# Four feed-forward layers: fp32 products replaced by three fp32r products of high and low parts

### Which function is being tuned?

```python
def _layer(x, p):
    ln1w, ln1b, aw, ab, pw, pb, ln2w, ln2b, fw, fb, mw, mb = p
    x = x + _attention(_layernorm(x, ln1w, ln1b), aw, ab, pw, pb)
    h = _layernorm(x, ln2w, ln2b)
    h = jax.nn.gelu(h @ fw + fb, approximate=False) @ mw + mb      # fw 256 x 1024, mw 1024 x 256
    return x + h
```

### Which lines change?

The eight weight blocks are split in place into a high part rounded to fp32r and the rest: GpSimd does this for each layer once the weights have landed (`ffn_pool`), the high parts in `w1[1]` and `w2[1]`, the low parts over the raw weights. ScalarE and VectorE round one half each of `hT`, and VectorE subtracts to get its low part. ScalarE writes Gelu into two buffers in `hn`; VectorE copies each block to fp32r and subtracts (`ffn_dve_split`). TensorE makes high times high, low times high and high times low, all fp32r, into the same bank. The four bias matmuls now stand together ahead of the second product.

```diff
--- before.py
+++ after.py
@@ -108,6 +108,7 @@
                                           offset=scratch_at + 4 * ROUNDED_AT)
         w_all = nc.alloc_sbuf_tensor_at("w_all", [P, 4 * K2 * 1024], F32, offset=w_at)
         wp_rounded = nc.alloc_sbuf_tensor_at("wp_rounded", [P, 2 * 4 * K2 * D], F32R, offset=wp_at)
+        w_rounded = nc.alloc_sbuf_tensor_at("w_rounded", [P, 4 * K2 * 1024], F32R, offset=w_at)
         hT_rounded = nc.alloc_sbuf_tensor_at("hT_rounded", [P, K2 * N], F32R, offset=hT_at)
         ps = ctx.enter_context(nc.psum_tensor("ps", [P, 8, CHUNK], F32))
 
@@ -232,31 +233,78 @@
             for dst, src in (first, second, third):
                 sp.dma_start(dst, src).then_inc(ffn_w[par], 16)
 
-        def ffn_pe(pe, loads, c, h0, hidden, b2row):
-
+        ffn_split, ffn_x_hi, ffn_x_lo, ffn_hid = (sem("ffn_" + n) for n in ("weights_split", "x_high", "x_low",
+                                                                           "hidden_split"))
+        W1N = K2 * 1024
+        ffn_w1 = {"lo": w_rounded[:, 0:W1N].rearrange("p (k n) -> p k n", k=K2),
+                  "hi": w_rounded[:, W1N:2 * W1N].rearrange("p (k n) -> p k n", k=K2)}
+        ffn_w2 = {"lo": w_rounded[:, 2 * W1N:3 * W1N].rearrange("p (k n) -> p k n", k=8),
+                  "hi": w_rounded[:, 3 * W1N:4 * W1N].rearrange("p (k n) -> p k n", k=8)}
+        hid_hi, hid_lo, fx_hi, fx_lo = carve((8, N), (8, N), (K2, N), (K2, N), memory=rounded)
+        ffn_h, ffn_x = {"hi": hid_hi, "lo": hid_lo}, {"hi": fx_hi, "lo": fx_lo}
+        ffn_raw = hn[:, :, :].rearrange("p t d -> p (t d)").rearrange("p (a n) -> p a n", a=2)
+
+        def ffn_pool(pool, l):
+
+            if l:
+                pool.wait_ge(y_psum, 4 * l + 4)
+            pool.wait_ge(ffn_w[0], 48 * l + 48)
+            for k in range(K2):
+                pool.tensor_copy(ffn_w1["hi"][:, k, :], w1[0][:, k, :])
+            for a in (0, 4):
+                pool.tensor_copy(ffn_w2["hi"][:, a:a + 4, :], w2[0][:, a:a + 4, :])
+            pool.drain()
+            for k in range(K2):
+                pool.tensor_tensor(ffn_w1["lo"][:, k, :], w1[0][:, k, :], own(ffn_w1["hi"])[:, k, :], ALU.subtract)
+            for a in (0, 4):
+                ins = pool.tensor_tensor(ffn_w2["lo"][:, a:a + 4, :], w2[0][:, a:a + 4, :],
+                                         own(ffn_w2["hi"])[:, a:a + 4, :], ALU.subtract)
+            ins.then_inc(ffn_split, 1)
+
+        def ffn_pe(pe, l, c, h0, b2row):
             nh = 8
-            pe.wait_ge(ffn_w[0], 48 * loads)
+            terms = (("hi", "hi"), ("lo", "hi"), ("hi", "lo"))
+            pe.wait_ge(ffn_split, l + 1)
+            pe.wait_ge(ffn_x_hi, 2 * l + 2)
             for j in range(nh):
                 if j >= 4:
                     pe.wait_ge(hid_ready, h0 + j - 3)
-                for k in range(K2):
-                    ins = pe.matmul(bank(j % 4), w1[0][:, k, j * P:(j + 1) * P], hT[:, k, :], start=(k == 0),
-                                    stop=(k == K2 - 1))
+                for n, (i, x_) in enumerate(terms):
+                    if j == 0 and n == 2:
+                        pe.wait_ge(ffn_x_lo, l + 1)
+                    for k in range(K2):
+                        ins = pe.matmul(bank(j % 4), ffn_w1[i][:, k, j * P:(j + 1) * P], ffn_x[x_][:, k, :],
+                                        start=(n == 0 and k == 0), stop=(n == 2 and k == K2 - 1))
                 ins.then_inc(hid_psum, 1)
+            for t in range(T):
+                pe.matmul(bank(4 + t, D), one_row, b2row, start=True, stop=False)
             for m in range(nh):
-                pe.wait_ge(hid_ready, h0 + m + 1)
+                pe.wait_ge(ffn_hid, 8 * l + m + 1)
                 for t in range(T):
-                    if m == 0:
-                        pe.matmul(bank(4 + t, D), one_row, b2row, start=True, stop=False)
-                    ins = pe.matmul(bank(4 + t, D), hidden[:, m, t * P:(t + 1) * P], w2[0][:, m, :], start=False,
-                                    stop=(m == nh - 1))
+                    for n, (i, h_) in enumerate(terms):
+                        ins = pe.matmul(bank(4 + t, D), ffn_h[h_][:, m, t * P:(t + 1) * P], ffn_w2[i][:, m, :],
+                                        start=False, stop=(m == nh - 1 and n == 2))
                     if m == nh - 1:
                         ins.then_inc(y_psum, 1)
 
-        def ffn_act(act, h0, func, bias, hidden):
+        def ffn_act(act, l, h0, func, bias):
+            act.activation(ffn_x["hi"][:, 0, :], hT[:, 0, :], ACT.Copy).then_inc(ffn_x_hi, 1)
             for j in range(8):
                 act.wait_ge(hid_psum, h0 + j + 1)
-                act.activation(hidden[:, j, :], bank(j % 4), func, bias=bias(j)).then_inc(hid_ready, 1)
+                if j >= 2:
+                    act.wait_ge(ffn_hid, 8 * l + j - 1)
+                act.activation(ffn_raw[:, j % 2, :], bank(j % 4), func, bias=bias(j)).then_inc(hid_ready, 1)
+
+        def ffn_dve_split(dve, l, h0):
+            dve.tensor_copy(ffn_x["hi"][:, 1, :], hT[:, 1, :]).then_inc(ffn_x_hi, 1)
+            dve.wait_ge(ffn_x_hi, 2 * l + 2)
+            dve.tensor_tensor(ffn_x["lo"], hT[:, :, :], own(ffn_x["hi"]), ALU.subtract).then_inc(ffn_x_lo, 1)
+            for j in range(8):
+                dve.wait_ge(hid_ready, h0 + j + 1)
+                dve.tensor_copy(ffn_h["hi"][:, j, :], ffn_raw[:, j % 2, :])
+                dve.drain()
+                dve.tensor_tensor(ffn_h["lo"][:, j, :], ffn_raw[:, j % 2, :], own(ffn_h["hi"])[:, j, :], ALU.subtract)\
+                    .then_inc(ffn_hid, 1)
 
         def ffn_dve(dve, c, acc):
             for t in range(T):
@@ -1744,7 +1792,6 @@
                     carve((K2, W3), (K2, D), (W3,), (K2, D), (T, W3), (T, W3), (T, W3), (T, W3), (T, self.W),
                           *[(T, D)] * 9, (K2, N), (K2, N), ends=ends)
                 self.buffers, self.c, self.cT, self.zT = more[0:5], more[5:9], more[9], more[10]
-                self.hidden = scratch[:, 4096:4096 + 8 * N].rearrange("p (a b) -> p a b", a=8)
 
             def component(self, part, i, h=None):
 
@@ -2583,6 +2630,8 @@
             pool.memset(ln_mv[:, :, :], 0.0)
             pool.drain().then_inc(ones_ready, 1)
             first.pool(pool)
+            for l in range(LAYERS):
+                ffn_pool(pool, l)
             cross1.pool(pool, CROSS1)
             self1.pool(pool, SELF1)
             cross2.pool(pool, CROSS2)
@@ -2607,8 +2656,7 @@
                 quat.pe(pe, 4 * l + (QUAT + 1), l)
                 ln(4 * l + (QUAT + 2), 2 * l + 4)
                 pe.wait_ge(stage_done, 4 * l + (QUAT + 3))
-                ffn_pe(pe, l + 1, l + 1, 8 * l, quat.hidden,
-                       rows[0:1, ds(l * D + row_at["mproj_b"][0], D)])
+                ffn_pe(pe, l, l + 1, 8 * l, rows[0:1, ds(l * D + row_at["mproj_b"][0], D)])
             for i, (norm_at, stage_at, stage) in enumerate(later_stages):
                 ln(norm_at, NL + i)
                 stage.pe(pe, stage_at)
@@ -2628,7 +2676,7 @@
                 ln_act(act, 4 * l + (QUAT + 2), 2 * l + 4, lambda k: dcol("ln2_w", l * 2 + k),
                        lambda k: dcol("ln2_b", l * 2 + k), then=ACT.Gelu)
                 act.wait_ge(stage_done, 4 * l + (QUAT + 3))
-                ffn_act(act, 8 * l, ACT.Gelu, lambda j: dcol("fc_b", l * 8 + j), quat.hidden)
+                ffn_act(act, l, 8 * l, ACT.Gelu, lambda j: dcol("fc_b", l * 8 + j))
             for i, (norm_at, stage_at, stage) in enumerate(later_stages):
                 ln_act(act, norm_at, NL + i)
                 stage.act(act, stage_at)
@@ -2653,6 +2701,7 @@
                 ln_dve(dve, 4 * l + (QUAT + 2), 2 * l + 4, x0, hn, lambda k: dcol("ln2_w", l * 2 + k),
                        lambda k: dcol("ln2_b", l * 2 + k))
                 dve.wait_ge(stage_done, 4 * l + (QUAT + 3))
+                ffn_dve_split(dve, l, 8 * l)
                 ffn_dve(dve, l + 1, x0)
                 dve.drain().then_inc(stage_done, 1)
             dve.tensor_tensor(x[:, :, :], x[:, :, :], x0[:, :, :], ALU.add)
```

### Where does the old version spend its time?

How to read it: one execution, slowest core, us unless ns; L and a number is a source line. 1 busy time by engine, 2 the same in 40 slices (tenths; PEclk the granted TensorE clock), 3 DMA queues, 4 the chain that set the end, 5 groups by cost and what they waited for, 6 DMA issues and landing times.

```text
span 2752.8 us, 47877 instructions
## 1 busy us (share of the span) xinstructions
PE 2480.7 (90%) x19374; PEld 1866.2 (68%) x19374; DVE 1490.6 (54%) x3039; ACT 1104.0 (40%) x1831; POOL 626.8 (23%) x754
## 2 busy tenths in 40 slices
PE   6999999978898888779989999979998999999678
PEld 3778888645455467458767777757996778777445
DVE  5665564263552646457766555546666555455342
ACT  3333333232322322333255656534443555555421
POOL 1121111000000000110156565500004555555000
PEclk9999999989899889889999999988999999999779
DMA  3000000011001011022110010011211100000232
GB/s 124 25 25 25 25 25 31 19 65 53 22 31 53 0 46 58 24 85 92 48 49 26 29 46 26 2 62 62 92 47 49 49 26 26 26 26 2 84 108 100
DMA packets 74641, 124.72 MB, mean 45 GB/s; under 512 B 5653, under 2 KB 56119, under 8 KB 74424
## 3 DMA queue, kind: packets, MB, share of 16 engines
q1 hardware_dynamic: 74424, 121.66, 13.1%
HBM read 121.12 MB, written 0.52 MB: 44 GB/s over the span
## 4 chain that ended last, share of the span: by engine, by line
PE 74%; DVE 14%; ACT 4%; issue 2%; DVEq 2%; POOL 2%; POOLq 1%; DMA 1%; SPq 0%; ACTq 0%
PE ps L365 8%; PE ps L1417 7%; PE ps L874 7%; PE ps L380 6%; PE ps L1394 5%; PE ps L892 4%; PE ps L859 4%; PE ps L822 3%; PE ps L860 3%; PE ps L843 3%; PE ps L243 2%; PE ps L251 2%; PE ps L1788 2%; PE ps L1405 1%; DVE w_all L1194 1%
## 5 line engine op out<-in xcount | busy, mean ns | idle before, releaser
L1186 DVE TENSOR_REDUCE scratch<-ps 128x1 f32<-128x512 f32 (+1 forms) x512 | 270.5, 570 | 168.9 <-PE ps L860 168.7
L874 PE MATMUL ps<-consts,w_all 128*128 128x128 f32 (+1 forms) x1664 | 278.8, 281 | 38.4 <-DVE w_all L1194 23.4
L1125 ACT ACTIVATE w_all<-ps 128x512 f32<-128x512 f32 x256 | 153.5, 600 | 339.1 <-PE ps L874 339.1
L1130 ACT ACTIVATE w_all<-ps,scratch 128x512 f32<-128x512 f32 (+1 forms) x384 | 257.5, 708 | 6.5 <-DVE scratch L1188 6.5
L874 PEld LDWEIGHTS ps<-consts,w_all 128*128 128x128 f32 (+1 forms) x1664 | 195.5, 140 | 87.1 <-issue 33.3
L365 PE MATMUL ps<-rounded 128*128 128x512 f32 x984 | 240.2, 403 | 7.7 <-issue 5.3
L1194 DVE COPY w_all<-ps 128x512 f32<-128x512 f32 (+1 forms) x256 | 125.2, 489 | 215.7 <-PE ps L874 215.4
L1011 POOL TENSOR_TENSOR rounded<-w_all,rounded 64x512 fp32r<-64x512 f32 x240 | 231.9, 966 | 25.3 <-issue 1.3
L365 PEld LDWEIGHTS ps<-rounded 128*128 128x128 f32 x984 | 189.0, 195 | 51.1 <-DVE rounded L519 5.8
L1417 PE MATMUL ps<-scratch 128*128 128x256 f32 (+2 forms) x896 | 205.4, 383 | 0.0
L859 PE MATMUL ps<-rounded,hT_rounded 128*128 128x512 f32 (+1 forms) x512 | 202.0, 394 | 2.9 <-ACT scratch L1104 2.8
(11 more groups left out here) (369 smaller groups left out, 4158.0 us busy)
## 6 DMA issues: line engine op xcount, KB each, us to landing
scratch<-in_ctxT SPq DMA_DIRECT2D x32, 801.0 KB, 5.7
w<-in_w_l SPq DMA_DIRECT2D x16, 1024.0 KB, 7.6
scratch<-in_ctx SPq DMA_DIRECT2D x24, 512.0 KB, 5.6
w<-in_w_l SPq DMA_DIRECT2D x16, 512.0 KB, 4.2
w<-in_w_l SPq DMA_DIRECT2D x27, 256.0 KB, 3.2
scratch<-in_w_l SPq DMA_DIRECT2D x6, 1024.0 KB, 13.2
w<-in_fc_w SPq DMA_DIRECT2D x8, 512.0 KB, 4.7
w<-in_mproj_w SPq DMA_DIRECT2D x4, 1024.0 KB, 7.7
```

Of the source, the lines that this page charges most:

```text
L874: ins = pe.transpose(ps[0:n, 4, i * P:(i + 1) * P], self.p[J % 2][:, kt * P:kt * P + n], ident)
L1130: act.activation(self.p[J % 2][:, a:z], ps[:, 0:4, :].rearrange("p a b -> p (a b)")[:, a:z], ACT.Exp, bias=self.st[:, J % 2:J % 2 + 1]).th ...
L1186: dve.tensor_reduce(part[:, c:c + 1], bank(c, self.WIDTHS[c]), AX.X, ALU.max)
```

### How fast was the old version?

| what | value |
|---|---|
| median of the runs | 2755.53 us |
| the profiled execution: its own time, its span | 2754.59 us, 2752.8 us |
| busy TensorE / VectorE / ScalarE / GpSimd, share of the span | 90% / 54% / 40% / 23% |
| chain that ended last: share of TensorE, VectorE | 74%, 14% |
| chain: first product (L243), second product (L251) | 3%, 2% |
| Gelu of one hidden block on ScalarE (L259), 128x512 | 687 ns |
| in the mixtures: VectorE copy to fp32r (L517), subtraction (L519), 128x512 | 427 ns, 692 ns |
| first matmul of the first product, first and last layer | 630.6 us, about 971 us |

### What was predicted before the run?

TensorE was taken to bound the feed-forwards: 4.3 us saved a layer, 17 us over four, less 2 us for a VectorE slowed by GpSimd, gave 2740 us, 8 times in 10 between 2729 and 2751 us.

### What happened to the run time?

Run time stayed within half a per cent, down by 0.48%.

The changed kernel takes 2740.95 us (median of 5 runs, 2739.84 to 2743.17) against 2755.53 us; the ratio is 0.9952, 95% interval 0.9941 to 0.9963. The profiled execution took 2740.42 us with a span of 2738.6 us.

The account below looks back on a forecast made before the run.

Parts of the forecast that it names:

- TensorE sets the end of the feed-forward: Feed-forward of layer 0: the waits are one run of TensorE matmuls, 32.8 us before; VectorE and ScalarE only follow.
- the times of its matmuls can be read from the experts of the same shapes: Feed-forward products: mixture-of-experts 2 runs these shapes and the same VectorE split back to back, in 10.91 and 11.51 us.
- 28.5 us for layer 0: Feed-forward of layer 0 after the change: 0.8 + 10.9 + 3.2 + 2.1 + 11.5 us, instead of 32.8 us.
- rounding and handovers: Feed-forward: rounding the activations comes new onto the path, about 0.8 us, from a 687 ns activation plus a handover.
- first product: Feed-forward: 48 fp32r matmuls take 10.9 us as in the experts, plus 3.2 us for the low clock.
- bias: Feed-forward: the four bias matmuls keep about 2.1 us on the path.
- second product: Feed-forward: 96 fp32r matmuls take 11.5 us, as in the experts.
- The low clock at the start stays: Start of each feed-forward: 0.82 of the clock granted over its first 18 us before; the same 3.2 us loss expected again.
- 17 us over four layers: The four feed-forwards: gain from the faster products, 4.3 us a layer, before the deduction for VectorE running slower.
- 2 us for GpSimd and VectorE in each other's way: Attentions: VectorE may run slower while GpSimd splits weights; 2 us taken off in all.
- the bound of 16 us a layer: Attention: at most 16 GpSimd passes of 512 columns at 966 ns, under 16 us, off the path inside 72 us.
- The strongest way to slower: Attentions: GpSimd and VectorE block each other at shared memory ports, each attention grows 6 us, 2762 us; slower had 0.06.

### Why was the prediction right in its time, and where its terms were off?

The prediction was 2740 us, a gain of 15.5 us; measured were 2740.95 us, a gain of 14.6 us. The time is right, but partly by luck: two terms were off in opposite directions. The forecast had 17 us gained and 2 us lost, 15 us in sum; the traces have 22.7 us gained and 11.9 us lost, 10.8 us in sum. What is left up to the 14.6 us is 2.6 us in stages that the change does not touch, and the difference between the two profiled executions of each kernel and the medians. The main cause of the outcome: TensorE needs 22.7 us less for the four feed-forwards, and 11.9 us of that are lost again because GpSimd's splitting of the weights and VectorE's products of the attention take turns at SBUF, one whole instruction at a time. Both numbers are means of two profiled executions of each kernel, cut at the norms. With the same GpSimd work moved to the end of the attention, where VectorE has no operation with both operands in SBUF, the kernel took 2727.95 us and the attentions took as long as before the change (277.6 us, against 276.4 and 279.1 us).

- **TensorE sets the end of the feed-forward, and the times of its matmuls can be read from the experts of the same shapes: right.** The forecast was 28.5 us for layer 0 instead of 32.8 us. Measured were 27.4 us: rounding and handovers 0.84 us (forecast 0.8), first product 13.96 us (10.9 and 3.2 for the low clock), bias 1.92 us (2.1, though the forecast's own rows have four times 0.62 us, 2.5 us, for it), second product 10.64 us (11.5). That last term was over-sized by 0.9 us, because it was counted up to the last matmul: 96 took 11.51 us in the experts. The 32.8 us end where VectorE's first addition starts, and by then 87 matmuls are done here, in 10.64 us; the last nine run beside the additions, for 1.07 us. The matmuls themselves are no faster than in the experts. The windows, first the experts in the kernel before, then layer 0 after, up to VectorE's first addition and behind it (us, then PE busy, PEld busy, DVE busy, ACT busy, POOL busy, PEclk, DMA share, GB/s):

```profile
1928.79:1940.30 11.51, 11.51 (x97) 11.51 (x97) 7.30 (x8) 4.29 (x3) 0.00 (x0) 1.00 0.28 99
```

```profile
650.84:661.48 10.64, 10.64 (x89) 10.64 (x90) 0.03 (x1) 0.31 (x2) 0.00 (x0) 1.00 0.00 0
661.48:662.55 1.07, 1.07 (x9) 0.86 (x8) 1.05 (x3) 0.00 (x0) 0.00 (x0) 1.00 0.00 0
```

- **The low clock at the start stays: right.** The first product of the changed kernel was granted 0.80 on average over its 13.97 us, so it lost 2.8 us (13.97 x 0.20); before it was granted 0.82 over 16.98 us and lost 3.1 us. It is a mixture of two levels: 0.50 of full clock (1.2 GHz) was granted from 634.95 to 640.40 us and 1.00 (2.4 GHz) from 640.44 us on, behind a norm in which TensorE was busy for 3.22 of 8.53 us. The loss did not grow with the shorter matmuls.
- **17 us over four layers: too small.** It was 22.7 us, 5.7 us a layer instead of 4.3. In layer 0 the stretch on the chain gained 5.5 us, and 0.9 us of the surplus over 4.3 us is the second product counted to its last matmul.
- **2 us for GpSimd and VectorE in each other's way: too small by a factor of six.** It is 11.9 us by the traces, and 12.6 us by the medians when only GpSimd's passes were added to the kernel before (2768.56 us against 2755.95 us). The prediction priced GpSimd's work by its own busy time and called it off the path, and it named the right mechanism only as the way to slower. (GpSimd's price alone was low too: a subtraction of 512 columns at 966 ns, where one of 1024 took 2348 ns undisturbed; the bound of 16 us a layer held, with 14.2 us busy in layer 0.) The 2 us were taken off for a VectorE that runs slower, without a row for their size; what happens is that whole instructions of GpSimd keep VectorE waiting. In the stretch where GpSimd works, the chain stood on TensorE before the change, and VectorE had some time to spare; its 128x512 products took 1535 ns instead of 683, used that time up and went beyond it, so VectorE became the one waited for. Where GpSimd's work was put to the end of the attention they took 684 ns.
- **The strongest way to slower, 6 us an attention: the right mechanism, sized too large.** It is 3.0 us an attention. The held products alone cost more, 16.1 us over four layers from VectorE's first to its fourth addition of the projection's bias; 4.9 us came back, as TensorE starts three of the attentions at full clock behind the shorter feed-forward (1.00 granted instead of 0.53 at the start of layer 1), which the sum did not have. Against the kernel with late passes VectorE was busy 25.8 us more over the four attentions (219.4 us against 193.6 us, its operations summed up from the traces, queue waits left out). 8.2 us of that only took the place of waiting for TensorE ahead of those additions (27.7 to 19.5 us), and 4.6 us more of waiting are gone behind them; what is left, 13.0 us, is near the 12.5 us between the attentions of the two.

The Trainium skill, in "SBUF — State Buffer", section "Who interferes with whom", says that the port pair which VectorE and GpSimd share is an exclusive lock for a whole instruction, and that it also holds for a VectorE operation with two inputs in SBUF against a GpSimd operation that reads SBUF. The traces agree: a product of 0.68 us took 2.84 us and ended 0.55 us behind GpSimd's subtraction; one beside a mere copy waited too (839 ns on average); an addition with one input in PSUM ran at 1.00 us beside a subtraction. By that rule the cost could have been seen beforehand as a mutual wait and not as a small slowing; its size hangs on the time that VectorE has to spare there.

What stays open: one attention differs by up to 2.6 us between two executions of the kernel before (73.8 and 76.4 us in layer 0), and nothing here shows why. So the 11.9 us are good to a few us: with GpSimd's passes moved the kernel is 13.0 us faster by the medians, and with the passes alone it is 12.6 us slower. The kernel in which GpSimd copies the weights in place of subtracting (2722.91 us) is 5.0 us faster by the medians than the one with late passes, though their profiled spans are 0.6 us apart; that is not explained either.

### What carries over to other kernels?

Work given to GpSimd is free only where VectorE has no operations with both operands in SBUF, or has more time to spare than GpSimd will hold it. That TensorE sets the pace is not enough: it did so in the early part of the attention, and VectorE's waits of 0.3 and 1.7 us between its products were used up. Look for a stretch in which VectorE works from PSUM and waits, and begin GpSimd there with a wait, as one line did here (2727.95 us instead of about 2741 us). Cutting GpSimd's instructions smaller did not help here: both engines then wait more often, 2741.13 us. When a part of the sum is called off the path, ask for each engine that it meets there how long that one will be kept waiting. A chain leaves an engine where the next one starts, so a term taken from a whole product is too long where its last matmuls run beside the next engine: 87 of 96 counted here. And cut the span at fixed points in more than one execution before a difference in untouched stages is believed: here it went from 5.4 to 0.3 us.

### What did the runs show of the hardware that was not expected?

- The clock that is granted at the start of an attention depended on the feed-forward before it: with the fp32 matmuls 0.53 to 0.58 was granted over its first 3.6 us and VectorE's first wait was 4.7 to 4.9 us, with the fp32r ones 1.00 and 3.2 us, in layers 1 to 3 of every profile. Why is not shown.
- GpSimd and VectorE alternate by whole instructions, and both pay: a subtraction of 128x1024 took 2348 ns alone and up to 2847 ns between products, and pieces of 128x256 took 1381 ns on average in the second half of the work, against about 727 ns where no product ran.
- A one-operand copy on GpSimd shuts VectorE's two-operand products out like a subtraction does, and is itself held up: 1408 ns instead of 1040 ns on average.
